# Clearing the routed-row buffer of the first expert layer batch by batch, in place of eight counted pads

## The chip, the cores and the metric

The kernel runs on one core of one Trainium2 chip. The metric is the device time of one execution in microseconds (us), the median of several runs. Lower is better.

## The reference

A small two-layer transformer on `x` (16 batches of 112 rows of 256) with a context `ctx` (16 x 375 x 256). Cut to what matters here:

```python
x = x + xattn0(layernorm(x), ctx)        # 16 heads of 16, self and cross
x = x + ffn0(layernorm(x))               # 8 experts, each row goes to one
x = x + xattn1(ctx, ctx, layernorm(x))   # one head of 256
x = x + ffn1(layernorm(x))               # 16 experts, capacity 112

def ffn0(x):                             # x: 1792 rows
    e = argmax(x @ Wr + br)              # the row's expert
    return relu(x @ W1[e] + b1[e]) @ W2[e] + b2[e]
```

## The kernel before, in words

The program has four phases, each a block in which the five engines run their own instruction streams; at the end of a block all engines meet at a barrier (line 227 is the line the profile gives it). The change lies in the first phase, `attention0`, and in what it hands to the second, `ffn0`.

`attention0` is a software pipeline over the 16 batches, written out as 21 steps (`unrolled_steps`, b = 0 to 20). In step b it prepares queries and keys of batch b, finds score maxima of batch b-2, does logits, exponentials and values of batch b-3, and routes batch b-4: normalise (`r.stats`, `r.rstd` on POOL, `r.norm`), turn and score on PE, pick the expert (`r.choose`), count (`r.count` on PE), find each row's place (`r.place_rows`, `r.place_done` on DVE), and scatter the 112 rows to DRAM (`r.scatter`, an indirect DMA from POOL, line 1328). Steps 16 to 19 are the drain, in which no new batch comes in.

The rows go to `sorted0`, a DRAM tensor with a region of REGION = 1792 + 128 = 1920 rows for each of the 8 experts; a row is 257 words (1028 bytes), 256 of data and the row's number. `ffn0` later reads tiles of 128 rows from each region (lines 1450 to 1457). The last tile of an expert is only partly full, so rows behind the last real one must hold an empty row: zeros, and the number N = 1792, which the later scatter drops. `g_.empty` is an SBUF tile of such rows, filled by POOL early on.

In the kernel before, those empty rows are written in the drain. PE sums the counts of batches 0 to 13 (`total(b - 5)`, line 1018), DVE adds the start of each region (`nexts_i`, line 864), and SP then reads each expert's place from `nexts_i` and writes 352 empty rows from there on (`pad`, lines 302 to 309; five in step 18 and three in step 19). POOL waits for all eight pads and then scatters batches 14 and 15 one after the other, both in step 19 (lines 524 to 528); step 18 has no scatter.

What sets the order around the change: every engine runs its stream in the order written, and a wait holds all that stands behind it on that engine. On SP a step is: `load_context(b + 1)` (lines 347, 348), then a wait for `high_done` (line 404), then 12 copies of query and key parts into `k_stack` and `q_stack` (lines 340, 367), the spill of the transposed context (383) and an expert's weights (362). On ACT the rows of maxima go into `q_stack` by a DMA of their own (`maxima_out`, line 565), and PE waits for it before `first_logits` (line 988). On POOL a step is: `r.rstd(b - 4)` (lines 1377, 1379), `ln(b + 1)`, `add_c(b - 2)`, the splitting of queries and keys, and at its end the scatter. On DVE the end of step 18 is `r.stats` of batch 15 (lines 1370, 1373), then `r.place_rows` and `r.place_done` of batch 14 (line 1318). In step 19 `r.norm` of batch 15 (line 1387) waits for `r.rstd` of batch 15, and from it hang turn, score, choice, count, place and scatter of batch 15, and `lay_out` on DVE.

`keep_busy` (line 149) issues matmuls whose result nobody reads. Each call of `times` is seen as `2 x times` matmul records. In step 19 there is one of 4 ahead of the count (line 1199) and one of 24 at the very end (line 1211), the last work of PE in the phase.

Of the kernel before, what the change touches and what calls it, by code (L numbers as in the profile page):

```python
# [10 lines left out]
I32 = mybir.dt.int32  # L11
# [211 lines left out]
def attention0(nc, a, g_):  # L223
# [3 lines left out]
    with ExitStack() as phase:  # L227
# [58 lines left out]
        r = router0(nc, g_, phase, bank[4], lambda n: bank[3 if n.c >= LATE else 5][0:T, 0:E0])  # L286
        bias_rows = r.rows[0][0:3, 0:D]
        bias_turned = r.rows[1][0:3, 0:D].rearrange("r (a n) -> r a n", a=2)
        nexts_i = sb("nexts_i", [1, E0], I32)

        def slot(k, n):
            return w_p[0:1, k // 6, k // 2 % 3, k % 2, 0:n]

        sizes = dict(tile_no=TILES, edges=ROW_TILES, regions=E0, one_row=E0, taken=E0, tiles_of=E0, tiles_to=E0,
                     owner=TILES, start=TILES, local=TILES, inside=TILES, offset=TILES)
        table = {name: slot(k, n) for k, (name, n) in enumerate(sizes.items())}
        passed = k_rest[0:1, 0, 0:TILES * E0].rearrange("t (j e) -> t j e", e=E0)
        ends = k_rest[0:1, 1, 0:TILES * E0].rearrange("t (j e) -> t j e", e=E0)
        over = k_rest[0:1, 0, 2 * P:2 * P + E0 * ROW_TILES].rearrange("t (e r) -> t e r", e=E0)
        PAD = P + 2 * T  # L300

        def pad(engine, experts):

            engine.wait_ge(s["nexts_ready"], 1)
            empty = g_.empty[0:PAD // 4, :].rearrange("p (o n) -> p o n", o=1).broadcast_to((PAD // 4, 4, ROW0))
            for e in experts:
                at = engine.value_load(nexts_i[0:1, e:e + 1], min_val=0, max_val=E0 * REGION - PAD)
                places = g_.sorted0[bass.ds(at, PAD), :].rearrange("(o p) n -> p o n", o=4)
                engine.dma_start(places, empty).then_inc(s["padded"], 16)

        s = {n: sem(n) for n in """consts wk_loaded w_loaded wv_loaded w_made bias_made bias_mm bias_ready x0_loaded x1_loaded x2_loaded x3_loaded x5_loaded bias_loaded out_loaded o_loaded sides_made sides_ready others_ready
            g_limit g_exp gate_step inv_gate_ready bv_mix bv_mm bv_t c_mm c_ready
            ln_stats_ready ln_mv_ready ln_eps_ready ln_rstd_ready xn_ready xc_ready
# [1 line left out]
            high_done rest_done mid_done low_done scored max_done msplit mt_mm mt_ready  # L315
            logits_mm exp_done pv_done pv_out turned_mm inverted scaled mixed_made mixed_mm mixed_ready wo_mm x1_ready
            dve_turns pool_turns sp_turns
            table_made totals nexts_ready padded table_step b1_mm b1_made""".split()}
        s_spill = [sem(f"ct_spilled{p}") for p in range(2)]
        s_ctx = [sem(f"ctx_loaded{p}") for p in range(2)]  # L320
        s_stack = [sem(f"stack_ready{p}") for p in range(3)]
        s_mr = [sem(f"max_ready{p}") for p in range(2)]
# [20 lines left out]
        def _(sp):  # L343
# [30 lines left out]
            def load_sides():  # L374
# [2 lines left out]
                sp.wait_ge(s["sides_made"], 3)  # L377
                load_side(0)

            def spill(b):  # L380
                sp.wait_ge(s["ct_ready"], b.count(2, 2))
                sp.sem_inc(s["sp_turns"], 1)
                sp.dma_start(g_.ct_dram[b.at()].rearrange("o p a n -> p (o a) n"), ct[b.parity][:, :, :]).then_inc(s_spill[b.parity], 16)

            def step(b):
                if (b + 1).real() and b.c != 1:

                    if b.c >= 1:
                        sp.wait_ge(s["ct_mm"], b.count())
                        sp.sem_inc(s["sp_turns"], 1)  # L390
                    load_context(b + 1)
                if b.c == 0:
                    sp.dma_start(xs[:, 2, :], a["x"][2]).then_inc(s["x2_loaded"], 16)
                    load_sides()
                    sp.wait_ge(s["ct_mm"], 1)
                    sp.sem_inc(s["sp_turns"], 1)
                    load_context(b + 2)
                    spill(b)
                if b.c == 3:
                    load_rows(FEW, B, "x5_loaded")  # L400
                if b.real():
                    if (b - 3).real():
                        sp.wait_ge(s["logits_mm"], (b - 3).count(16, 16))
                    sp.wait_ge(s["high_done"], b.count(6, 5))
                    copy_queries(sp, b, 0)
                    sp.wait_ge(s["high_done"], b.count(6, 6))
                    copy_keys(b, 0)
                    sp.wait_ge(s["low_done"], b.count(2, 1))
                    copy_queries(sp, b, 1)
                    copy_queries(sp, b, 2)  # L410
                    sp.wait_ge(s["mid_done"], b.count(2, 2))
                    copy_keys(b, 1)
                    sp.wait_ge(s["low_done"], b.count(2, 2))
                    copy_keys(b, 2)
                    if b.c > 0:
                        spill(b)
                    if b.c == 1:
                        load_side(1)
                        load_side(2)
                if b.c == 0:  # L420
                    load_rows(3, FEW, "x3_loaded")
                if FIRST <= b.c < FIRST + E0:
                    load_expert(b - FIRST)
                if b.c == FIRST + E0:

                    sp.wait_ge(r.own["emptied"], 2)
                    sp.dma_start(g_.sorted0[E0 * REGION:E0 * REGION + P, :], g_.empty[:, :]).then_inc(g_.s_zero, 16)
# [5 lines left out]
            def load_later(b):  # L433
                if b.c == B + 1:
                    sp.wait_ge(s["logits_mm"], 16 * (B - 2))
                    sp.wait_ge(s_mr[(B - 2) % 2], 16 * (1 + (B - 2) // 2))
                    load_down(0, E0 // 2)
                    sp.wait_ge(s["logits_mm"], 16 * (B - 1))
                    sp.wait_ge(s_mr[(B - 1) % 2], 16 * (1 + (B - 1) // 2))
                    load_down(E0 // 2, E0)  # L440
                if b.c == 4:
                    for b_, n in ((g_.bq, "L1_xattn_bq"), (g_.bv, "L1_xattn_bv")):
                        for k in range(2):
                            sp.dma_start(b_[:, k:k + 1], a[n][k * P:(k + 1) * P].rearrange("(p o) -> p o", o=1)).then_inc(g_.s_biases, 16)
                    sp.dma_start(g_.row[:, :], a["L1_xattn_bo"].rearrange("(o n) -> o n", o=1).broadcast_to((T, D))).then_inc(g_.s_biases, 16)
                    sp.dma_start(g_.wg[:, :, :], a["L1_ffn_Wg"].rearrange("(k p) e -> p k e", p=P)).then_inc(g_.s_biases, 16)
                    sp.dma_start(g_.b1_rows, a["L0_ffn_b1"].rearrange("e (f p) -> (e f) p", p=P)).then_inc(g_.s_b1, 16)
                if b.c == B + 2:
                    pad(sp, range(0, 5))
                if b.c == B + 3:  # L450
                    sp.wait_ge(s["logits_mm"], 16 * B)
                    pad(sp, range(5, E0))

            def whole_step(b):
                step(b)
# [9 lines left out]
        def _(pool):  # L465
# [34 lines left out]
            def step(b):  # L500
# [16 lines left out]
                        nc.gpsimd.tensor_tensor(parts[b.parity][:, 2, :, :], rest[:, :, :],  # L517
                                                parts[b.parity][:, 1, :, :], ALU.subtract).then_inc(s["low_done"], 1)
                if b.c == B + 1:
                    for name, step_, count in (("tile_no", 1, TILES), ("edges", P, ROW_TILES), ("regions", REGION, E0)):  # L520
                        nc.gpsimd.iota(table[name], [[step_, count]], base=0, channel_multiplier=0,
                                       allow_small_or_imprecise_dtypes=True).then_inc(s["table_made"], 1)
                    nc.gpsimd.memset(table["one_row"], 1.0).then_inc(s["table_made"], 1)
                if b.c == B + 3:
                    pool.wait_ge(s["padded"], 16 * E0)
                    r.scatter(pool, b - 5, r.rows, g_.sorted0, E0 * REGION)
                if (b - 4).real() and b.c != B + 2:
                    r.scatter(pool, b - 4, r.rows, g_.sorted0, E0 * REGION)

            unrolled_steps(pool, step)  # L530
# [116 lines left out]
        def _(dve):  # L647
# [79 lines left out]
            def lay_out():  # L727
# [3 lines left out]
                    pattern = "t (o e) -> t o e" if rows else "t (j o) -> t j o"  # L731
                    return table[name].rearrange(pattern, o=1).broadcast_to(to)

                dve.wait_ge(s["totals"], 2)
                vec.tensor_copy(table["taken"], bank[7][0:1, 0:E0]).then_inc(step, 1)
                dve.wait_ge(step, 1)
                vec.tensor_tensor(over, wide("taken", False, (1, E0, ROW_TILES)), wide("edges", True, (1, E0, ROW_TILES)),
# [43 lines left out]
            def step(b):  # L781
# [73 lines left out]
                if b.c == B + 2:  # L855
# [2 lines left out]
                    r.place_done(b - 4)  # L858
                    dve.wait_ge(s["b1_mm"], 1)
                    nc.vector.tensor_copy(g_.b1[:, :, :], bank[0][:, 0:E0 * (F0 // P)].rearrange("p (e f) -> p e f", e=E0)).then_inc(s["b1_made"], 1)  # L860
                if b.c == B + 1:
                    dve.wait_ge(s["table_made"], 4)
                    dve.wait_ge(s["totals"], 1)
                    nc.vector.tensor_tensor(nexts_i[:, :], bank[2][0:1, 0:E0], table["regions"], ALU.add).then_inc(s["nexts_ready"], 1)
                if b.c == B + 3:
                    lay_out()

# [3 lines left out]
        def _(pe):  # L871
# [93 lines left out]
            def total(n):  # L965

                pe.wait_ge(r.s["placing"], n.count(3, 1))
                to = bank[7 if n.c == B - 1 else 2]
                nc.tensor.matmul(to[0:1, 0:E0], r.ones[:, 0:1], g_.acc[1 - n.parity][:, :], start=True, stop=True).then_inc(s["totals"], 1)

            def turn_context(b, h):
                for c, (lo, keys) in enumerate(CHUNKS):
# [19 lines left out]
            def slots(b):  # L992
# [22 lines left out]
                    first_logits(n)  # L1015
                if n.c == B - 1:
                    keys(2, 4)
                    total(b - 5)
                    for k in range(0, 12, 2):
                        sums(k, k + 2)  # L1020
                        keys(k + 4, k + 6)
# [87 lines left out]
            def step(b):  # L1109
# [22 lines left out]
                if (b - 3).real():  # L1132
                    turn(b - 3, 0)
                    turn(b - 3, 1)
                    if b.c == B + 2:
                        pe.wait_ge(s["nexts_ready"], 1)
                    if b.c > B:
                        g_.keep_busy(bank[2], 7 if b.c == B + 1 else 2)
                if (b - 1).real():
# [1043 lines left out]
```

## Time and profile before

| | |
|---|---|
| median of 3 runs | 738.21 us (737.65 to 738.25) |
| the profiled execution's own time | 740.62 us |
| its span in the profile | 738.6 us |
| PE busy | 705.9 us (96%) |
| DVE busy | 424.5 us (57%) |
| ACT busy | 333.4 us (45%) |
| POOL busy | 216.1 us (29%) |
| moved by DMA | 129.04 MB in 100390 packets |

PE is the matrix engine (PEld its weight loads), DVE the vector engine, ACT the scalar engine, POOL the engine that also issues indirect DMAs, SP the engine that issues most plain DMAs (SPq is its queue of instructions; POOLq and ACTq likewise). The profile gives the start and length of each instruction, how long its engine had been idle before it and which event ended that. The granted clock of PE is 1.00 at 2.4 GHz and 0.50 at 1.2 GHz. The drain lies at 352 to 408 us of the span; `ffn0` follows to 504, and the two other phases after that.

### The profile page before, as it was taken

The page shows a single profiled execution, that of the slowest core. Times are in us where ns is not written, and L with a number is a line of the kernel's source. Part 1 is how long each engine was busy: PE and PEld are TensorE (multiplying, and loading weights), DVE is VectorE, ACT ScalarE, POOL GpSimd, SP SyncE. Part 2 cuts the span into 40 slices and gives each one's busy share as a digit, 9 for nine tenths or more (in the row PEclk, how much of TensorE's full clock was granted, in tenths as well). Part 3 has the DMA queues.
Part 4 walks back from the last instruction along what each step waited for, and adds up shares of the span by engine and source line. Part 5 has one row for each costly group of instructions (what it writes and reads, how often), then busy time and mean ns, then how long its engine had stood idle before and what let it go on. Part 6 is the DMA issues. An engine that isn't in the chain of part 4 may idle for free. (4 is left out here: it accounts for less than half of the span.)

```text
span 738.6 us, 19554 instructions
## 1 busy us (share of the span) xinstructions
PE 705.9 (96%) x6813; PEld 577.8 (78%) x6814; DVE 424.5 (57%) x1269; ACT 333.4 (45%) x885; POOL 216.1 (29%) x359
## 2 busy tenths in 40 slices
PE   7889999999999999999899899998999989999997
PEld 6657777777777777777678898887888878898996
DVE  3866788777887777887764223313688861111111
ACT  3346566666666666675561243332555540101010
POOL 3222133331333322323121033332455531111111
PEclk9999999999999999999999999999999999999999
DMA  7974465444665345653545579924666624899960
GB/s 215 221 167 114 120 159 149 105 127 132 176 179 133 111 133 162 179 136 96 156 143 152 171 220 272 280 78 133 185 213 206 207 86 126 277 342 339 334 235 18
DMA packets 100390, 129.04 MB, mean 175 GB/s; under 512 B 23362, under 2 KB 85547, under 8 KB 100176
## 3 DMA queue, kind: packets, MB, share of 16 engines
q1 hardware_dynamic: 92960, 117.19, 54.0%
q0 software_dynamic: 3824, 8.46, 3.6%
q10 hardware_dynamic: 3520, 2.27, 1.1%
q8 instruction: 50, 0.82, 0.5%
q14 instruction: 36, 0.29, 0.1%
HBM read 74.68 MB, written 24.80 MB: 135 GB/s over the span
## 5 line engine op out<-in xcount | busy, mean ns | idle before, releaser
L791 DVE TENSOR_REDUCE neg_max<-psum 112x2 f32<-112x750 f32 x128 | 119.5, 933 | 16.0 <-PE psum L926 13.8
L580 ACT ACTIVATE probs<-psum 112x448 f32<-112x448 f32 (+1 forms) x192 | 100.2, 543 | 34.3 <-PE psum L946 29.1
L946 PEld LDWEIGHTS psum<-stacks 102*128 102x128 bf16 (+1 forms) x1024 | 62.6, 99 | 39.3 <-ACT probs L580 12.9
L946 PE MATMUL psum<-stacks 102*128 102x112 bf16 (+1 forms) x1024 | 79.8, 214 | 3.2 <-DMA stacks<-mt 2.1
L926 PE MATMUL psum<-stacks 96*128 96x487 bf16 (+1 forms) x256 | 74.5, 374 | 2.7 <-DMA stacks<-rings 1.8
L2132 PEld LDWEIGHTS psum<-e_xt,rings 128*128 128x128 f32 x512 | 70.8, 191 | 7.9 <-issue 1.6
L2145 PE MATMUL psum<-rings,e_hid 128*112 128x256 f32 x256 | 72.4, 380 | 0.0
L2132 PE MATMUL psum<-e_xt,rings 128*128 128x112 f32 x512 | 71.2, 273 | 0.4 <-ACT e_xt L2082 0.4
L2101 DVE TENSOR_SCALAR e_hid<-psum 128x448 f32<-128x448 f32 x16 | 10.0, 624 | 89.8 <-PE psum L2132 89.8
L2082 ACT COPY e_xt<-psum 128x224 f32<-128x224 f32 x16 | 5.5, 346 | 101.8 <-PE psum L2121 101.8
L961 PE MATMUL psum<-probs,rings 128*32 128x112 f32 (+2 forms) x1536 | 50.9, 264 | 0.0
L1531 ACT ACTIVATE t_hid<-psum,b 128x128 f32<-128x128 f32 x84 | 26.3, 364 | 49.6 <-PE psum L1604 49.6
L979 PE MATMUL psum<-rings 128*128 128x375 f32 x128 | 47.6, 494 | 1.1 <-issue 0.7
L792 DVE TENSOR_REDUCE neg_max<-psum 112x2 f32<-112x224 f32 x128 | 48.6, 380 | 0.0
L149 PE MATMUL psum<-ident 128*128 128x128 f32 x304 | 42.4, 296 | 4.4 <-POOL ident L478 2.1
L1604 PEld LDWEIGHTS psum<-t_xt,t_w 128*128 128x128 f32 x336 | 40.3, 192 | 6.8 <-issue 5.0
L1604 PE MATMUL psum<-t_xt,t_w 128*128 128x128 f32 x336 | 41.4, 276 | 4.2 <-issue 3.3
L149 PEld LDWEIGHTS psum<-ident 128*128 128x128 f32 x304 | 39.5, 209 | 4.7 <-issue 2.8
L2067 POOL DMA_INDIRECT out<-e_y,e_index x16 | 15.2, 952 | 94.8 <-DVE e_y L2109 68.3
L1503 POOL DMA_INDIRECT made<-t_y,t_index x21 | 23.3, 1111 | 58.5 <-issue 45.7
L961 PEld LDWEIGHTS psum<-probs,rings 128*32 128x32 f32 (+2 forms) x1536 | 36.2, 110 | 4.6 <-ACT probs L580 0.2
L1617 PE MATMUL psum<-stacks,t_hid 128*128 x168 | 39.6, 379 | 0.0
(232 smaller groups left out, 1419.6 us busy)
## 6 DMA issues: line engine op xcount, KB each, us to landing
rings<-in_L_ffn_w SPq DMA_DIRECT2D x32, 1024.0 KB, 7.8
stacks<-rings SPq DMA_DIRECT2D x96, 243.5 KB
ct_dram<-rings SPq DMA_DIRECT2D x16, 375.0 KB, 4.7
a_ct<-ct_dram SPq DMA_DIRECT2D x16, 375.0 KB, 4.4
a_ctx<-in_ctx SPq DMA_DIRECT2D x16, 375.0 KB
stacks<-q_parts SPq DMA_DIRECT2D x96, 56.0 KB
rings<-in_ctx SPq DMA_DIRECT2D x16, 256.0 KB
w<-in_L_ffn_W SPq DMA_DIRECT2D x8, 512.0 KB, 6.0
```

The source lines that it names most:

```text
L149: nc.tensor.matmul(to[:, 0:P], g.ident[:, :], g.ident[:, :], start=True, stop=True)
L580: nc.scalar.activation(probs[k % PROBS][0:keys, :, :], src, ACT.Exp, scale=DH ** -0.5).then_inc(s["exp_done"], 1)
L791: nc.vector.tensor_reduce(neg_max[:, 0, h:h + 2], psum[0:T, pair:pair + 2, 0:S], AX, ALU.max, negate=True)
L792: nc.vector.tensor_reduce(neg_max[:, 1, h:h + 2], psum[0:T, pair:pair + 2, S:KV], AX, ALU.max, negate=True).then_inc(s["max_done"], 1)
L926: last = nc.tensor.matmul(bank[side(n) + 2 - 2 * (k % 2) + j][0:rows, 0:KV], q_flat[n.third][0:QK, h * T:h * T + rows], k_stack[n.third][0 ...
L946: last = nc.tensor.matmul(key_bank(n, k)[0:wide, j * T:(j + 1) * T], k_flat[n.third][:, first:first + wide], q_stack[n.third][:, h, :], st ...
L961: last = nc.tensor.matmul(bank[6 + g // 2][32 * j:32 * j + 32, col:col + T], v[n.parity][0:keys, chunk, h, :], probs[k % PROBS][0:keys, j, ...
L979: last = nc.tensor.matmul(bank[home(b) + (0, 3)[h]][:, 0:S], w_p[:, a_, 2, h, :], ct[b.parity][:, a_, :], start=(a_ == 0), stop=(a_ == 1))
L1604: last = nc.tensor.matmul(up_bank(j, f)[:, f % 2 * P:(f % 2 + 1) * P], w1_now[j.parity][:, k, f * P:(f + 1) * P], xt2[j.parity][:, k, :], ...
L1617: last = nc.tensor.matmul(bank[6 + n.parity][:, 0:D], hid[n.parity][:, f, :], w2[:, bass.ds(e, 1), f, :].rearrange("p o d -> p (o d)"), st ...
L2132: last = nc.tensor.matmul(bank[2 * e.parity + f // 4][:, f % 4 * C1:(f % 4 + 1) * C1], g.ring1[e.quarter][:, k, f * P:(f + 1) * P], xt[e.p ...
L2145: last = nc.tensor.matmul(bank[6 + n.parity][0:C1, 0:D], hid[n.parity][:, f, :], g.ring2[n.quarter][:, f, :], start=(f == 0), stop=(f == K ...
```

## The change

Every row of every region that could hold a routed row is cleared in steps spread over the phase. `clear(n)` writes rows n x 112 to (n + 1) x 112 of all 8 regions by one DMA of SP: 112 partitions x 8 rows of 1028 bytes, 896 pieces, 0.92 MB. Since the counts up to batch n are at most (n + 1) x 112, batch n can only land in rows that clears 0 to n cover. SP issues clear(b - 2) in steps 3 to 17 right behind the load of the next context, and clear(0) too in step 3: 16 clears, 14.7 MB. POOL's scatter of batch n waits for clear(n). The eight pads, `nexts_i`, the first `total` and their waits go, and POOL scatters batch 14 in step 18 and batch 15 in step 19. The diff, cut to its core:

```diff
-        PAD = P + 2 * T
-
-        def pad(engine, experts):
-
-            engine.wait_ge(s["nexts_ready"], 1)
-            empty = g_.empty[0:PAD // 4, :].rearrange("p (o n) -> p o n", o=1).broadcast_to((PAD // 4, 4, ROW0))
-            for e in experts:
-                at = engine.value_load(nexts_i[0:1, e:e + 1], min_val=0, max_val=E0 * REGION - PAD)
-                places = g_.sorted0[bass.ds(at, PAD), :].rearrange("(o p) n -> p o n", o=4)
-                engine.dma_start(places, empty).then_inc(s["padded"], 16)
...
+        s_clear = [sem(f"clear{p}") for p in range(4)]
...
+            def clear(n):
+                regions = g_.sorted0[0:E0 * REGION, :].rearrange("(e r) n -> r e n", e=E0)[n.c * T:(n.c + 1) * T]
+                empty = g_.empty[0:T, :].rearrange("t (o n) -> t o n", o=1).broadcast_to((T, E0, ROW0))
+                sp.dma_start(regions, empty).then_inc(s_clear[n.quarter], 16)
...
+                if (b - 3).real() and b.c <= B + 1:
+                    sp.wait_ge(s_mr[(b - 3).parity], (b - 3).turn(16, 16))
+                    if b.c == 3:
+                        sp.wait_ge(r.own["emptied"], 2)
+                        clear(b - 3)
+                    clear(b - 2)
...
-                if b.c == B + 2:
-                    pad(sp, range(0, 5))
-                if b.c == B + 3:
-                    sp.wait_ge(s["logits_mm"], 16 * B)
-                    pad(sp, range(5, E0))
...
-                if b.c == B + 3:
-                    pool.wait_ge(s["padded"], 16 * E0)
-                    r.scatter(pool, b - 5, r.rows, g_.sorted0, E0 * REGION)
-                if (b - 4).real() and b.c != B + 2:
+                if (b - 4).real():
+                    pool.wait_ge(s_clear[b.quarter], (b - 4).turn(16, 16, 4))
                     r.scatter(pool, b - 4, r.rows, g_.sorted0, E0 * REGION)
...
-                dve.wait_ge(s["totals"], 2)
+                dve.wait_ge(s["table_made"], 3)
+                dve.wait_ge(s["totals"], 1)
...
-                if b.c == B + 1:
-                    dve.wait_ge(s["table_made"], 4)
-                    dve.wait_ge(s["totals"], 1)
-                    nc.vector.tensor_tensor(nexts_i[:, :], bank[2][0:1, 0:E0], table["regions"], ALU.add).then_inc(s["nexts_ready"], 1)
...
-                    total(b - 5)
...
-                    if b.c == B + 2:
-                        pe.wait_ge(s["nexts_ready"], 1)
```

The rest of the diff drops the `regions` row of a table (one of three iota instructions of POOL in step 17) and lets `total` write to one bank only.

## Rows read from the trace of the kernel before

**Rows 1.** Windows of the phase: busy us of each engine, granted clock, DMA share, GB/s

```profile
62.00:66.00 4.00, 4.00 (x20) 3.18 (x19) 2.62 (x8) 1.50 (x5) 1.44 (x3) 1.00 0.04 10
227.80:250.40 22.60, 22.49 (x281) 17.03 (x280) 18.24 (x50) 14.44 (x34) 7.13 (x10) 1.00 0.53 147
243.00:245.00 2.00, 2.00 (x12) 1.68 (x11) 1.45 (x6) 0.91 (x2) 0.21 (x2) 1.00 0.07 18
394.00:396.00 2.00, 2.00 (x17) 1.86 (x16) 1.48 (x8) 0.00 (x0) 0.62 (x2) 1.00 0.74 219
```

**Rows 2.** Timeline of one full step: start, length, instruction, idle before and what ended it

```profile
227.75 0.39 PEld L946 LDWEIGHTS psum<-stacks 102*128 102x128 bf16 x7 [0.22 <-issue]
...
238.51 0.42 SPq L348 DMA_DIRECT2D rings<-in_ctx  x1
...
241.72 0.74 ACTq L565 DMA_DIRECT2D stacks<-mt  x1
...
243.62 0.59 ACT L612 COPY rings<-psum 128x512 f32<-128x512 f32 x1 [1.93 <-PE psum L1044]
```

**Rows 3.** Waits of SP's queue, 80 to 350 us: total, times, longest

```profile
SPq L404 <- ACT q_parts L637: 134.0, 12, 12.8
```

**Rows 4.** Length of each issue by line, ns min/median/max: line 1466 and line 565

```profile
L1466 SPq DMA_DIRECT2D sorted<-empty x14: 567/570/1016, 430.1 to 479.3; - x14
...
L565 ACTq DMA_DIRECT2D stacks<-mt x16: 743/762/1377, 42.8 to 375.4; - x16
```

**Rows 5.** Timeline of the drain, a scatter in its usual place ahead of POOL's next pair

```profile
381.76 0.16 DVE L1318 TENSOR_TENSOR r_place_i<-r_place,r_start 112x1 int32<-112x1 f32 x1
...
382.82 0.99 POOL L1328 DMA_INDIRECT sorted<-r_rows,r_place_i  x1 [5.22 <-DVE r_place_i L1318]
...
383.39 12.54 SPq L309 DMA_DIRECT2D sorted<-empty  x8
...
383.85 0.20 POOL L1377 TENSOR_TENSOR r_deviation<-r_mv,eps 112x1 f32<-112x1 f32 x1
```

**Rows 6.** Timeline of the drain, batches 14 and 15

```profile
395.31 0.19 POOL L1377 TENSOR_TENSOR r_deviation<-r_mv,eps 112x1 f32<-112x1 f32 x1 [10.61 <-DVE r_mv L1373]
...
395.58 0.16 DVE L1318 TENSOR_TENSOR r_place_i<-r_place,r_start 112x1 int32<-112x1 f32 x1
...
396.19 0.41 DVE L1387 TENSOR_SCALAR r_rows<-xs,r_mv,r_deviation 112x256 f32<-112x256 f32 x1 [0.35 <-POOL r_deviation L1379]
...
397.92 1.14 PE L149 MATMUL psum<-ident 128*128 128x128 f32 x8
...
399.86 7.25 PE L149 MATMUL psum<-ident 128*128 128x128 f32 x48
400.01 0.16 DVE L1318 TENSOR_TENSOR r_place_i<-r_place,r_start 112x1 int32<-112x1 f32 x1
...
402.13 0.99 POOL L1328 DMA_INDIRECT sorted<-r_rows,r_place_i  x1 [5.98 <-DMA sorted<-empty]
...
403.42 0.94 POOL L1328 DMA_INDIRECT sorted<-r_rows,r_place_i  x1 [0.30 <-issue]
...
408.30 3.14 PE L149 MATMUL psum<-ident 128*128 128x128 f32 x26 [1.19 <-PEq L227]
```

**Rows 7.** Landing of the scatters of batch 14, then of batch 15 (line 1328)

```profile
DMA to landing us min/median/max: 2.6/2.6/2.6
...
DMA to landing us min/median/max: 4.4/4.4/4.4
```

**Rows 8.** POOL's sequencer at the first barrier (line 227)

```profile
L227 POOLq COMPARE_BRANCH  x1: 38/38/38, 407.9 to 407.9; - x1
```

**Rows 9.** Windows of the drain: the granted clock is the third figure from the end

```profile
400.00:402.00 2.00, 2.00 (x11) 2.00 (x12) 1.79 (x8) 0.00 (x0) 0.00 (x0) 0.56 0.03 9
402.00:404.00 2.00, 2.00 (x13) 2.00 (x12) 1.07 (x7) 0.00 (x0) 1.56 (x2) 0.58 0.16 45
```

**Rows 10.** Timeline, PE's first work behind the next barrier (line 1447)

```profile
503.82 2.47 PE L149 MATMUL psum<-ident 128*128 128x128 f32 x20 [0.42 <-PEq L1447]
```

More of the change, by code:

```diff
@@ L288, in attention0 @@
         bias_turned = r.rows[1][0:3, 0:D].rearrange("r (a n) -> r a n", a=2)
-        nexts_i = sb("nexts_i", [1, E0], I32)
         def slot(k, n):
             return w_p[0:1, k // 6, k // 2 % 3, k % 2, 0:n]
-        sizes = dict(tile_no=TILES, edges=ROW_TILES, regions=E0, one_row=E0, taken=E0, tiles_of=E0, tiles_to=E0,
+        sizes = dict(tile_no=TILES, edges=ROW_TILES, one_row=E0, taken=E0, tiles_of=E0, tiles_to=E0,
                      owner=TILES, start=TILES, local=TILES, inside=TILES, offset=TILES)
@@ L317, in attention0 @@
             dve_turns pool_turns sp_turns
-            table_made totals nexts_ready padded table_step b1_mm b1_made""".split()}
+            table_made totals table_step b1_mm b1_made""".split()}
         s_spill = [sem(f"ct_spilled{p}") for p in range(2)]
+        s_clear = [sem(f"clear{p}") for p in range(4)]
         s_ctx = [sem(f"ctx_loaded{p}") for p in range(2)]
@@ L519, in step @@
                 if b.c == B + 1:
-                    for name, step_, count in (("tile_no", 1, TILES), ("edges", P, ROW_TILES), ("regions", REGION, E0)):
+                    for name, step_, count in (("tile_no", 1, TILES), ("edges", P, ROW_TILES)):
                         nc.gpsimd.iota(table[name], [[step_, count]], base=0, channel_multiplier=0,
@@ L967, in total @@
                 pe.wait_ge(r.s["placing"], n.count(3, 1))
-                to = bank[7 if n.c == B - 1 else 2]
-                nc.tensor.matmul(to[0:1, 0:E0], r.ones[:, 0:1], g_.acc[1 - n.parity][:, :], start=True, stop=True).then_inc(s["totals"], 1)
+                nc.tensor.matmul(bank[7][0:1, 0:E0], r.ones[:, 0:1], g_.acc[1 - n.parity][:, :], start=True, stop=True).then_inc(s["totals"], 1)
             def turn_context(b, h):
```

## The prediction, made before the changed kernel ran

> **What bounds the kernel now.** I read the page first, then windows of single steps, then the waits, then the timeline around the drain. In a full step PE is busy 22.49 of 22.60 us at the full clock, and every other engine less [rows 1]: the full steps go by PE's work, and an edit on SP, POOL or the DMA queues costs there only what reaches PE. The drain is different. The change sits there too, so I followed what ends the phase. POOL's sequencer leaves its last wait at 407.9 us [rows 8]. Its last scatter starts at 403.42 and lands 4.4 us later, at 407.8 [rows 6, 7], so this scatter is the last arrival at the barrier. PE's filler of 24 ends at 399.86 + 7.25 = 407.11 and PE starts again at 408.30, 1.19 us later [rows 6]. At the barrier behind `ffn0`, where PE comes last, it starts 0.42 us after its own end [rows 10]. So PE has about 0.8 us in hand now and is the next to bound. What comes after the barrier is unchanged and starts from it; I carry any shift of the barrier to the end one for one.
>
> **Part 1, the pads go.** Eight issues over 12.54 us [rows 5] go from SP. Today POOL idles 5.98 us until the pads land, then issues scatter 14 at 402.13 and scatter 15 at 403.42 [rows 6]. Place 15 is ready at 400.01 + 0.16 = 400.17. A scatter usually starts 0.90 us after its place is written (381.76 + 0.16 to 382.82 [rows 5]), so scatter 15 could start at 401.07: the pads hold it 2.35 us. This is the gain in sight. It can't all be had, since PE's filler is in the way at 407.11: the next phase could start at 407.11 + 0.42 = 407.53, 0.77 us earlier than 408.30. `total` for batches 0 to 13 (one tiny matmul), the `nexts_i` add on DVE and one iota on POOL go as well. They sit in stretches of step 18 in which exponentials on ACT pace the loop, and in front of POOL's 5.22 us of idle time [rows 5]; I cost them at nothing. Were that cover gone, each is an instruction of at most 0.2 us, as the adds and places in these rows.
>
> **Part 2, scatter 14 moves to the end of step 18.** This is the step I take to decide the case. POOL executes in order. In the kernel before, its next work behind step 18's start is the pair for batch 15 (deviation and power, lines 1377 and 1379), which starts at 395.31, as soon as its input is there, and lets the norm of batch 15 start at 396.19 [rows 6]. Now scatter 14 stands ahead of that pair, and it waits for place 14, written by DVE only at 395.58 + 0.16 = 395.74, behind the statistics of batch 15. So:
> - scatter 14 starts at 395.74 + 0.90 = 396.64 and holds POOL 0.99 us, to 397.63.
> - The pair follows 0.04 us behind (383.81 to 383.85 [rows 5]), at 397.67 in place of 395.31: 2.36 us late.
> - Norm of batch 15 starts at 398.55, and from it hang turn, score, choice, count, place: place 15 is written at 400.17 + 2.36 = 402.53.
> - Scatter 15 starts at 402.53 + 0.90 = 403.43. It stood at 403.42. The whole 2.35 us that the pads gave back are spent.
>
> Its landing takes between 2.6 us (scatter 14 today, with nothing of its kind before it) and 4.4 us (scatter 15 today, right behind another) [rows 7]. I take 3; POOL is then free at 406.4, at most 407.8, and stops being the last. `lay_out` on DVE moves by 2.36 us too. It is over before 404 today [rows 9], so before 406.4 then.
>
> **Part 3, PE behind that.** PE does nothing useful while it waits for norm 15; the filler of 24 starts at 399.86 + 2.36 = 402.22. How long it takes is a matter of clock. At full clock 26 such records take 3.14 us [rows 6], 0.121 each, so 48 take 5.8 us. Today they take 7.25, since the granted clock is 0.56 and 0.58 over 400 to 404 [rows 9]: half rate for 1.76 + 1.68 = 3.4 us, from about 400.2 to 403.7, after PE had little to do around the waits for batch 15. Those waits grow. If the fall comes at the same time, it meets the filler of 8 ahead of the count (397.92 + 2.36 = 400.28, 1.14 us at full clock, about 2.2 at half), which delays the count by 0.8 us, and the filler of 24 runs from 403.0 nearly all at full clock, to about 409.1. If it comes as late as it does now relative to the filler, the filler ends at 402.22 + 7.25 = 409.47. With no loss at all it would end at 408.0. I take 409.2. PE then starts the next phase at 409.2 + 0.42 = 409.6, against 408.30: **+1.3 us**, with +0.1 and +1.6 as ends of this term.
>
> **Part 4, sixteen clears in the steps.** A clear is 0.92 MB. SP issues it behind the context load, at 238.93 in the step shown [rows 2], where it waits afterwards some 11 us (134.0 over 12 steps [rows 3]). Issue: 128 x 2 pieces take 0.57 us [rows 4]; in proportion 896 pieces are 2.0 us, at most; hidden in that wait. Transfer: the queues are busy until about 243 and then idle (share 0.07 [rows 1]); at the pads' 219 GB/s [rows 1] a clear takes 4.2 us, to about 247.6, before SP's next copies. Who could be hurt is the row of maxima that ACT sends at 241.72 [rows 2], which PE needs at 227.75 + 22.6 = 250.35. Even behind the whole clear, and with a landing of 2.6 us, it is there at 250.2. So nothing, but without much room. On this the Trainium skill (DMA: Bandwidth & Descriptors, Queues, rings and completion order) says that each DMA engine takes turns between the queue rows that have work; by that the maxima need not wait for the clear, and the term stays zero with more room. Step 3 has two clears, 8.4 us into a stretch that is idle today (62 to 66: share 0.04 [rows 1]). Between ACT's issue and PE's need lie 8.6 us in a full step [rows 2]; behind both clears the maxima would be there after 8.4 + 2.6 us, 2.4 late, once, if the order is strict. I take 0. The last two clears go out in steps 16 and 17, two steps ahead of their scatters, as all others. So POOL's new wait on each scatter costs no more than its own instruction.
>
> **Sum.** Pads -2.35, order on POOL +2.36, then PE's filler in place of the landing: the phase ends 1.3 us later. The profiled execution has 740.62 us for a span of 738.6, and would have 741.9; the median of the runs is 738.21, 2.41 us below it, and the shift goes there as it is: **739.5 us**. A measurement can tell 0.2%, here 1.48 us, so the forecast lies just inside "no difference", and its upper part outside.
>
> **Rivals.**
> 1. *No difference at all (chance 0.17).* The clock falls and recovers in PE's longer wait, the fillers run at full clock, and the barrier comes at 408.0 + 0.42: 738.3 us. For it: the loss today is 3.4 us of half rate, which could fit in the wait. Against it: the fall would have to come earlier than it did.
> 2. *Faster, 737.4 us (0.05).* POOL isn't held, because place 14 is written before the pair's input is there, or the scatter's wait doesn't block it. Then PE's filler, ending at 407.11, sets the barrier: -0.77 us. It decides if the pair for batch 15 still starts near 395.3. Against it: the pair's input is there by 395.31 and the place only at 395.74 [rows 6], 0.43 us the wrong way round, and POOL's stream has the scatter first.
> 3. *Slower by the clock, 740.7 to 741.5 us (0.12).* If half rate lasts twice as long, another 3.4 us of it cost 1.7 us beyond 409.5: PE starts at 411.6, +3.3 us; with half of that, +2.5. For it: idle PE time ahead of the filler grows by 2.36 us. The Trainium skill (TensorE: Matmul & The Clock Gate, HAM oscillation) warns of just this, that work behind a long idle stretch of PE starts at the lower rate; the drop at 400 us agrees with it, but it puts no number on this case that the rows don't.
> 4. *Slower by the steps (0.13).* A clear has 896 pieces, and if the queue takes them no faster than they are moved, SP's issue lasts as long as the transfers. The ACT issue at 241.72 varies from 743 to 1377 ns [rows 4], so the two do meet somewhere. ACT has 1.93 - 0.74 = 1.2 us in hand behind it [rows 2]. If it had to wait for SP's issue, that would cost PE something from a clear's issue of 3.95 us on (238.93 to 242.88, then 0.74, then 243.62). At 4.2 us it is 0.25 us a step, 14 steps, 742 us; at 5 us 1.05 a step, 753 us.
>
> **How the numbers follow.** The forecast has 0.50, and with the 0.03 left for what I don't see the rivals make up the rest. Of the forecast's range, +0.8 to +1.8 us, some 0.2 lies beyond 1.48. Slower: 0.20 + 0.12 + 0.13 + 0.01 = 0.46. Faster by over 0.2% needs a gain of 1.48, twice what PE's filler leaves: 0.03. No difference: 0.51. The range goes from the first rival less the runs' scatter, 738.0, to the third's end, 741.5, and leaves out the second and the fourth, 0.18.
>
> **What would show it.** In the profile of the changed kernel: line 1328 for batch 14 near 396.6 and line 1377 for batch 15 right behind it, idle time put down to the place of batch 14; norm of batch 15 near 398.5; scatter 15 near 403.4; PE the last at the barrier, with 0.42 us before its next work in place of 1.19. Steps still 22.6 us long, and the DMA share of 243 to 247 up from near nothing. I am wrong if steps are longer, if the ACT issue at line 565 is longer than before in the full steps, or if the pair of batch 15 comes first.

## The result, and the profile after

| | before | after |
|---|---|---|
| time, median (range) of the runs of one comparison | 737.5 us (734.15 to 739.3), 12 | 742.16 us (738.39 to 746.79), 12 |
| ratio, 95% interval | | 1.0059 [1.0040, 1.0077] |
| profiled execution, its span | 740.62, 738.6 us | 742.46, 740.5 us |
| moved by DMA | 129.04 MB, 100390 packets | 140.88 MB, 112078 packets |
| first phase ends, PE starts again | 408.30 us | 411.00 us |

The changed kernel is slower by 4.3 us (3.0 to 5.7 by the interval). The forecast was 739.5 us, +1.3, with a range up to 741.5: "slower", to which the prediction gave 0.46, came true, and by more than its range allowed.

The timeline of the drain in the changed kernel (start, length, instruction, idle before and what ended it); line 1304 is the place, 1314 the scatter, 1363 POOL's pair, 1373 the norm:

```profile
395.72 0.16 DVE L1304 TENSOR_TENSOR r_place_i<-r_place,r_start 112x1 int32<-112x1 f32 x1
396.78 0.99 POOL L1314 DMA_INDIRECT sorted<-r_rows,r_place_i  x1 [11.94 <-issue]
397.80 0.20 POOL L1363 TENSOR_TENSOR r_deviation<-r_mv,eps 112x1 f32<-112x1 f32 x1
398.68 0.41 DVE L1373 TENSOR_SCALAR r_rows<-xs,r_mv,r_deviation 112x256 f32<-112x256 f32 x1 [2.70 <-POOL r_deviation L1365]
...
399.14 0.41 PE L1380 MATMUL psum<-ident,r_rows 112*128 112x112 f32 x2 [2.92 <-DVE r_rows L1373]
...
400.40 2.05 PE L149 MATMUL psum<-ident 128*128 128x128 f32 x8
...
402.91 7.68 PE L149 MATMUL psum<-ident 128*128 128x128 f32 x48
403.06 0.16 DVE L1304 TENSOR_TENSOR r_place_i<-r_place,r_start 112x1 int32<-112x1 f32 x1
404.12 0.98 POOL L1314 DMA_INDIRECT sorted<-r_rows,r_place_i  x1 [5.48 <-issue]
...
411.00 3.14 PE L149 MATMUL psum<-ident 128*128 128x128 f32 x26 [0.42 <-PEq L227]
```

These answer to [rows 6]. Scatter 14 stands ahead of the pair, the norm of batch 15 moves from 396.19 to 398.68, and PE now is the last at the barrier: it starts 0.42 us after its filler's end at 402.91 + 7.68 = 410.59. POOL was done long before:

```profile
L227 POOLq COMPARE_BRANCH  x1: 38/38/38, 406.8 to 406.8; - x1
```

From the start of place 14 to the start of the next phase, which takes out where the execution stood by then, it is 408.30 - 395.58 = 12.72 us before and 411.00 - 395.72 = 15.28 us after: +2.56 us. The windows of the same stretch show the granted clock (third figure from the end) that the fillers met; they answer to [rows 9]:

```profile
396.00:398.00 2.00, 0.22 (x2) 0.03 (x1) 0.00 (x0) 0.00 (x0) 1.19 (x2) 1.00 0.00 0
398.00:400.00 2.00, 0.42 (x3) 0.21 (x3) 0.47 (x2) 0.34 (x1) 0.57 (x1) 1.00 0.19 58
400.00:402.00 2.00, 2.00 (x11) 2.00 (x12) 1.00 (x6) 0.00 (x0) 0.00 (x0) 0.61 0.00 0
402.00:404.00 2.00, 1.75 (x11) 1.64 (x10) 1.24 (x8) 0.00 (x0) 0.00 (x0) 0.50 0.00 0
404.00:406.00 2.00, 2.00 (x11) 2.00 (x11) 1.83 (x10) 0.00 (x0) 0.98 (x1) 0.50 0.16 48
406.00:408.00 2.00, 2.00 (x15) 2.00 (x14) 0.24 (x2) 0.00 (x0) 0.00 (x0) 0.69 0.03 9
```

At 0.61 of 2 us, half rate lasted 0.39 x 2 x 2 = 1.56 us, and so on: 1.56 + 2 + 2 + 1.24 = 6.8 us, where it had lasted 3.4 before [rows 9]. Ahead of the drop PE worked 0.22 us in the window at 396 us and 0.42 in the one at 398; in the kernel before those two windows, not shown so far, were:

```profile
396.00:398.00 2.00, 0.99 (x8) 0.70 (x8) 0.47 (x2) 0.35 (x1) 0.15 (x1) 1.00 0.75 228
398.00:400.00 2.00, 1.56 (x13) 1.26 (x13) 1.40 (x9) 0.00 (x0) 0.00 (x0) 1.00 0.54 164
```

Half rate followed there too, from about 400.2 us, though PE had worked 0.99 and 1.56 of 2 us.

Away from the drain, a full step is as long as it was, and the clears are cheap to issue. The window of one full step, then the clears' own line (ns min/median/max of the issue) and the landing:

```profile
229.60:252.20 22.60, 22.49 (x280) 17.05 (x279) 18.23 (x51) 14.42 (x34) 7.13 (x10) 1.00 0.67 188
```

```profile
L372 SPq DMA_DIRECT2D sorted<-empty x16: 333/396/2834, 54.9 to 357.5; - x16
...
DMA to landing us min/median/max: 6.7/7.7/14.8
```

Two small things are off elsewhere. Between ACT's sending of the maxima in step 3, the step of the two clears, and in step 4 lie 21.93 us before and 22.29 after ("the interval behind step 3" below). The maxima sent in step 3 reach PE late, at the start of step 4:

```profile
61.23 0.79 ACTq L558 DMA_DIRECT2D stacks<-mt  x1
...
69.52 0.42 PEld L936 LDWEIGHTS psum<-stacks 102*128 102x128 bf16 x8 [0.78 <-issue]
69.55 0.55 PE L936 MATMUL psum<-stacks 102*128 102x112 bf16 x8 [0.21 <-DMA stacks<-mt]
```

And the first step of `attention1`, a phase that the change doesn't touch, takes 518.16 - 512.88 = 5.28 us where it took 4.89. DVE waits 0.52 us between two of its own instructions, which before followed each other (512.09 and 512.66 in the trace of before):

```profile
512.88 0.55 DVE L1843 TENSOR_REDUCE a_neg_max<-psum 112x1 f32<-112x375 f32 x1 [1.90 <-PE psum L1910]
...
513.91 0.43 DVE L1811 BATCH_NORM_STATS2 a_stats<-xs 112x6 f32<-112x256 f32 x1
514.86 0.18 DVE L1814 BATCH_NORM_AGGREGATE a_mv<-a_stats 112x2 f32<-112x6 f32 x1 [0.52 <-DVE a_stats L1811]
...
518.16 0.55 DVE L1843 TENSOR_REDUCE a_neg_max<-psum 112x1 f32<-112x375 f32 x1 [1.70 <-PE psum L1910]
```

### The profile page after: what moved, and what is told of

It reads as the page before. It is cut to its first block and busy times, and to the rows that moved or that the text cites. A ratio compares the mean times of both kernels' runs of the same rounds, so it can differ in the third digit from the quotient of the medians.

```text
span 740.5 us, 19518 instructions
## 1 busy us (share of the span) xinstructions
PE 707.0 (95%) x6812; PEld 579.3 (78%) x6813; DVE 424.9 (57%) x1268; ACT 333.1 (45%) x885; POOL 215.0 (29%) x358
## 2 busy tenths in 40 slices
DMA packets 112078, 140.88 MB, mean 190 GB/s; under 512 B 23530, under 2 KB 97235, under 8 KB 111864
## 3 DMA queue, kind: packets, MB, share of 16 engines
q1 hardware_dynamic: 104648, 129.04, 59.6%
```

## The experiments

Theory after the traces: POOL's order delays batch 15 by 2.36 us, PE's longer wait brings longer half rate, and the filler of 24, now last, carries it to the barrier. Rivals: the clears' traffic or POOL's waits for them cost the time; or the filler's length alone does. Single executions come to place 14 up to 4.2 us apart (392.50 to 396.72), so drains are compared by the interval from the start of place 14 to the start of the next phase ("the drain" below), and times by ratios to the kernel before on the same chip. A ratio on record is not the quotient of the two medians (run 2 has 737.48 us against 739.89, which would be 0.9967, and a ratio of 0.9995), so differences are read from the ratios. For what single traces can't say, the half rate of a mean execution is worked out from the clocks of all runs, (1 - granted clock) x 2 x span; it counts the whole execution. The trace of before has 8.6 us of half rate in all, 3.4 of them in the drain, and that of after 12.0, 6.8 of them in the drain.

**1. The pair first.** The changed kernel, with scatter 14 put behind the pair for batch 15, in step 19.

```diff
-                if (b - 4).real():
+                if b.c == B + 3:
+                    pool.wait_ge(s_clear[(b - 5).quarter], (b - 5).turn(16, 16, 4))
+                    r.scatter(pool, b - 5, r.rows, g_.sorted0, E0 * REGION)
+                if (b - 4).real() and b.c != B + 2:
```

> The changed kernel with one thing put back: POOL has no scatter at the end of step 18; it first makes the deviation and power of batch 15, then scatters batches 14 and 15. Theory A (POOL's order and the clock behind it are the loss): norm of batch 15 back at about 396.3 us, scatter of batch 15 near 401.1, PE's filler ends near 407.1 and sets the barrier, next phase starts near 407.5, 3.5 us ahead of the changed kernel's 411.0; time 3 to 3.5 us below the changed kernel, at or 0.8 us below the kernel before. Theory B (the clears' traffic in the full steps is the loss): only the placement moves, the time stays 1.5 us or more above the kernel before.

740.91 us, ratio 1.0006 [0.9981, 1.0032]. In the same comparison the changed kernel stood at 1.0055 (run 3), so the order on POOL is worth 0.0049 of 738 us, some 3.6 of the 4.1 us by which run 3 is slower (each ratio with its own interval of 1.6 to 1.9 us either way; the means of the twelve runs each, 740.4 and 743.6 us, lie 3.2 apart). Its timeline:

```profile
395.34 0.19 POOL L1366 TENSOR_TENSOR r_deviation<-r_mv,eps 112x1 f32<-112x1 f32 x1 [10.62 <-DVE r_mv L1362]
...
396.22 0.41 DVE L1376 TENSOR_SCALAR r_rows<-xs,r_mv,r_deviation 112x256 f32<-112x256 f32 x1 [0.35 <-POOL r_deviation L1368]
...
396.67 0.99 POOL L1317 DMA_INDIRECT sorted<-r_rows,r_place_i  x1 [0.48 <-issue]
...
399.89 5.62 PE L149 MATMUL psum<-ident 128*128 128x128 f32 x48
401.09 0.95 POOL L1317 DMA_INDIRECT sorted<-r_rows,r_place_i  x1 [3.44 <-issue]
...
405.94 3.14 PE L149 MATMUL psum<-ident 128*128 128x128 f32 x26 [0.42 <-PEq L227]
```

The norm is back at 396.22 and scatter 15 starts at 401.09, as Part 1 had worked out for a kernel without pads (401.07). In this execution there was no half rate in the drain: 48 records took 5.62 us, and the drain 10.33 us.

**2. The clears alone.** The kernel before, pads and all, with the same sixteen clears sent to a spare DRAM tensor.

```diff
+        g.spare0 = dram("spare0", (E0 * REGION + P, ROW0))
...
+                if (b - 3).real() and b.c <= B + 1:
+                    sp.wait_ge(s_mr[(b - 3).parity], (b - 3).turn(16, 16))
+                    if b.c == 3:
+                        sp.wait_ge(r.own["emptied"], 2)
+                        clear(b - 3)
+                    clear(b - 2)
```

> The kernel before, pads and all, plus the 16 clears at their places in SP's stream, written to a DRAM tensor nobody reads, with no wait of POOL on them (SP waits for them at the end of the phase). Theory A: same as the kernel before within 0.2%, scatter of batch 15 still near 403.4 us. Theory B: 1.5 to 4 us slower than the kernel before, with PE's waits in full steps or in step 3 grown.

737.48 us, ratio 0.9995 [0.9971, 1.0018]: the 14.7 MB of traffic and their issues cost nothing that can be told from zero, and by the interval at most 1.3 us. A traffic theory for the 4.3 us falls. The drain took 405.00 - 392.50 = 12.50 us, with 3.4 us of half rate as in before, and the interval behind step 3 was 22.10 us, +0.17. POOL doesn't wait for the clears in this run, so it says nothing on those waits; the trace of after does. Each of its first twelve scatters starts as long after its place is written as the same scatter before, 6.2 to 6.7 us, and the last four 0.89 to 0.90 us after. No scatter waited for a clear.

**3. The changed kernel again**, unchanged, in the same comparison.

> The changed kernel unedited, for a second trace and a second set of times on the chip that runs the others. Theory A: 2.5 to 3.5 us above the kernel before, next phase starts near 411 us if half rate lasts 6.8 us again, near 409.5 if it lasts 3.4. Theory B: the same median of about 4.4 us more, of which less than 3 lie in the drain.

742.96 us, ratio 1.0055 [1.0034, 1.0077]. The drain took 408.63 - 393.26 = 15.37 us; half rate lasted 0.2 + 1 + 1 + 1 + 0.22 in units of 2 us, again 6.8 us:

```profile
396.00:398.00 2.00, 0.88 (x5) 0.67 (x5) 0.47 (x2) 0.35 (x1) 0.18 (x1) 0.90 0.11 33
398.00:400.00 2.00, 2.00 (x11) 2.00 (x11) 1.00 (x6) 0.00 (x0) 0.00 (x0) 0.50 0.00 0
400.00:402.00 2.00, 1.75 (x10) 1.64 (x10) 1.32 (x9) 0.00 (x0) 0.01 (x1) 0.50 0.00 0
402.00:404.00 2.00, 2.00 (x12) 2.00 (x11) 1.83 (x10) 0.00 (x0) 0.98 (x1) 0.50 0.18 55
404.00:406.00 2.00, 2.00 (x18) 2.00 (x18) 0.15 (x1) 0.00 (x0) 0.00 (x0) 0.89 0.01 3
```

**4. The pair first, and a shorter last filler** (10 in place of 24, on top of experiment 1).

```diff
-                        g_.keep_busy(bank[4], 24)
+                        g_.keep_busy(bank[4], 10)
```

> As the version with POOL's pair first, and PE's last filler cut from 24 to 10 (20 records instead of 48; it computes nothing that is read). Theory A: POOL's landing of the scatter of batch 15 sets the barrier at about 404.5 to 405.5 us, the next phase starts 2 to 3 us earlier than with 24; the time falls by that, unless the clock of PE drops at the start of the next phase and takes 1.7 us of it back. Theory B: same shift, but from a level 1.5 us or more above the kernel before.

737.6 us, ratio 0.9954 [0.9933, 0.9976], faster than both kernels by the interval. The drain took 406.04 - 396.62 = 9.42 us, though half rate lasted 6.8 us here too:

```profile
400.99 4.64 PE L149 MATMUL psum<-ident 128*128 128x128 f32 x20
...
402.19 0.94 POOL L1317 DMA_INDIRECT sorted<-r_rows,r_place_i  x1 [3.52 <-issue]
...
406.04 3.61 PE L149 MATMUL psum<-ident 128*128 128x128 f32 x26 [0.42 <-PEq L227]
```

PE is the last even here, but by little: its 20 records end at 405.63, and the scatter lands 2.6 us after its start, at 404.8. So the filler's length decides how much of a half rate reaches the barrier: 20 records at half rate overrun the landing by 0.8 us, 48 in after by 3.8 (410.59 against 406.8).

**5 and 6. The shorter filler alone**, on the kernel before and on the changed kernel (the same edit).

> The kernel before with PE's last filler cut from 24 to 10 and nothing else. Theory A (before, POOL's landing at 407.8 us is the last arrival, PE the next): no gain, within 0.2% of the kernel before; POOL last at the barrier, next phase still starts near 408.3. Rival (PE's filler was the bound before too, or a shorter filler pays by itself): 0.3% faster or more.

> The changed kernel with PE's last filler cut from 24 to 10. Theory A: scatter of batch 15 starts near 404 us as in the changed kernel and lands near 406.7; PE's 20 records end at 405.4 (full rate) to 407.6 (half); next phase starts at 407 to 408, 3 us ahead of the changed kernel's 411.0; the time comes to the kernel before or 1 us above. Rival (the loss is the late scatter itself): the next phase stays at 409 or later and the time 0.4% above the kernel before.

Before with 10: 740.51 us, 1.0025 [0.9999, 1.0052]. Its drain was shorter, 403.78 - 392.63 = 11.15 us against 12.72, since scatter 15 landed 2.6 us after its start where it took 4.4 in before and 4.0 in run 2. But PE stood idle 2.77 us ahead of the next phase, and the filler there ran at half rate for a part, 4.77 us in place of 3.14, which takes back the 1.57 us. The clocks of all runs agree: 14.0 us of half rate in a mean execution against 8.6 in the kernel before.

```profile
400.70 0.94 POOL L1328 DMA_INDIRECT sorted<-r_rows,r_place_i  x1 [0.30 <-issue]
403.78 4.77 PE L149 MATMUL psum<-ident 128*128 128x128 f32 x26 [2.77 <-PEq L227]
```

The changed kernel with 10: 738.95 us, 1.0013 [0.9987, 1.0038], drain 11.29 us against 15.28. Against the changed kernel's 1.0059, from another comparison, that is 3.4 us less, and the two intervals don't overlap: the filler carried most of the loss to the barrier, as the theory has it. Half rate lasted 3.4 us in the drain of this execution (windows at 0.92, 0.50 and 0.73), though up to the filler it is the same code. The two edits are two ways to the same end: move PE's start forward, or shorten what PE still has to do.

**7. One clear a step**, on top of experiment 4: clear(b - 3) in steps 3 to 18, so that step 3 has one clear in place of two.

```diff
-                if (b - 3).real() and b.c <= B + 1:
-                    sp.wait_ge(s_mr[(b - 3).parity], (b - 3).turn(16, 16))
+                if (b - 3).real():
                     if b.c == 3:
                         sp.wait_ge(r.own["emptied"], 2)
-                        clear(b - 3)
-                    clear(b - 2)
+                    sp.wait_ge(s_mr[(b - 3).parity], (b - 3).turn(16, 16))
+                    clear(b - 3)
```

> Pair first and filler 10, as the version that was 0.46% faster than the kernel before, but clear(n) goes out one step later, one DMA in each step from 3 to 18, so that step 3 has one clear and not two. Theory A (two clears in step 3 delay ACT's row of maxima): PE's wait ahead of the first logits of batch 1 (0.8 to 1.4 us in three of four traces with two clears) is gone, time 0 to 1 us below that version. Rival (that wait is not the clears'): it stays.

735.84 us, 0.9978 [0.9954, 1.0002]. The interval behind step 3 was 21.93 us, as before, and PE no longer waits for those maxima. Over all traces: 21.92 or 21.93 in the six with one clear or none in step 3 (runs 5, 7, 8, 10, 11 and before), and 22.29, 21.92, 22.10, 22.43, 22.91, 21.95 and 22.15 in the seven with two (after, runs 1, 2, 3, 4, 6, 9), on average 22.25: the second clear costs between nothing and 1.0 us, 0.3 on average.

**8. A filler of 4**, otherwise as 7.

```diff
-                        g_.keep_busy(bank[4], 10)
+                        g_.keep_busy(bank[4], 4)
```

> As the one-clear-a-step version with PE's last filler cut further, from 10 to 4. Theory A: POOL's landing of scatter 15 is now last at the barrier; next phase starts 0.3 to 0.7 us earlier than with 10 where PE's clock was low, not earlier where it was full; time the same within 0.15%. If the clock falls more often in the next phase for want of filler, up to 1.7 us slower.

738.36 us, 1.0002 [0.9982, 1.0023]. The drain was no shorter (8.53 us against 8.73), since the last scatter ends it now, and the next phase's first filler took 5.89 us in place of 3.14. The times of the two can't be told apart by their intervals, but the clocks of the runs side with the trace: 15.3 us of half rate in a mean execution against 8.9 in run 7. So there are signs that the filler earns its place; it has only to end with the scatter.

**9. One DVE instruction put back** into the changed kernel, where the sum for the pads' addresses had been.

```diff
+                if b.c == B + 1:
+                    dve.wait_ge(s["table_made"], 3)
+                    nc.vector.tensor_copy(table["offset"][:, 0:E0], table["one_row"])
```

> The changed kernel with one small operation put back on VectorE in step 17, where the changed kernel had lost one (the sum for the clears' addresses); it copies 8 numbers and nobody waits for it. The first step of the next layer's attention took 4.89 us in each kernel that has such an operation and 5.28 us in each that has not. If the operations' places in VectorE's instruction stream make that difference, the step is back at 4.89 us (4.85 to 4.95) and the idle 0.5 us ahead of the variance there is gone. If the clears or their traffic make it, it stays at 5.28 us. The drain should show as in the changed kernel: 15.3 us from the start of placing 14 to the start of the next phase's filler, with half rate for 6.8 us, and step 3 at 22.3 to 22.5 us. Execution by itself: within 0.4 us of the changed kernel less 0.4, lost in the spread of single executions.

One execution, 738.4 us, so only its trace counts:

```profile
509.14 0.55 DVE L1846 TENSOR_REDUCE a_neg_max<-psum 112x1 f32<-112x375 f32 x1 [1.89 <-PE psum L1913]
...
510.17 0.43 DVE L1814 BATCH_NORM_STATS2 a_stats<-xs 112x6 f32<-112x256 f32 x1
510.74 0.18 DVE L1817 BATCH_NORM_AGGREGATE a_mv<-a_stats 112x2 f32<-112x6 f32 x1
...
514.04 0.55 DVE L1846 TENSOR_REDUCE a_neg_max<-psum 112x1 f32<-112x375 f32 x1 [1.70 <-PE psum L1913]
```

The stall is gone and the step takes 4.90 us. So an instruction that nobody waits for, 130 us earlier on the same engine, makes it: it is neither the clears nor the drain. The other 14 intervals gave some of it back (5.99 us in the tenth with the stall, 6.18 without), so that over the 15 intervals of the phase 86.47 us became 86.15, -0.32. The drain was as in the changed kernel: 407.59 - 392.55 = 15.04 us, with 6.8 us of half rate (windows at 0.59, 0.50, 0.50 and 0.71), the third trace of three.

**10. The same instruction in the kernel of experiment 7.**

> The kernel with one clear a step, the scatters behind the pair and the last filler at 10 multiplications, and with the same small operation on VectorE. If the place in the instruction stream is the cause: 4.89 us in the first step of the next layer's attention instead of 5.28, and the time 0.4 us under that of the kernel without it (735.8 us in its own comparison, ratio 0.9978 [0.9954, 1.0002]): about 735.4, ratio 0.997. If it is not: 5.28 us and ratio 0.9978 again.

735.35 us, 0.9976 [0.9955, 0.9998], and 4.89 us in that step. The ratio can't show 0.3 us, the trace does; the interval stands just below 1. Its drain took 401.87 - 393.07 = 8.80 us. Runs 4, 7 and 10, all with the pair first and a filler of 10, stand at 0.9954, 0.9978 and 0.9976, with intervals that overlap: this is the version to take, about 0.3% faster than the kernel before.

**11. A filler of 16** in the kernel of experiment 7.

> The kernel with one clear a step and the scatters behind the pair, with 16 multiplications in the last filler in place of 10 (and of the 24 of the kernel before). If the filler sets the end of the phase only where it lasts beyond the last scatter, 16 multiplications from about 396.7 us at half rate (0.43 us each after the 8 of the norm) take some 6 us and end about level with the last scatter's landing: no change in the interval from placing 14 to the next phase (8.7 us), and a higher mean clock than with 4 or 10. If the filler holds the phase as it did with 24, the interval grows by 1 us or more to 9.7. Ratio to before 0.997 to 0.999 in the first case, 0.999 to 1.001 in the second.

737.1 us, 0.999 [0.9969, 1.0011]. The drain took 404.60 - 396.06 = 8.54 us, with no half rate in this execution; the filler's end (400.31 + 3.84 = 404.15) and the scatter's landing (401.52 + 2.6 = 404.12) fall together. It can't be told apart from 10.

## Why the prediction was wrong in size

**Part 1 and Part 2 held.** Scatter 14 started 0.90 us after its place was written (395.88 to 396.78), held POOL 0.99 us, the pair followed at once, and the norm came 398.68 - 395.72 = 2.96 us after place 14 in place of 396.19 - 395.58 = 0.61: 2.35 us late against the 2.36 predicted. The landing took 2.6 us (404.12 to 406.8), not the 3 I took, and was not the last arrival either way. The 4.4 us of scatter 15 before, which I put down to the scatter right ahead of it, isn't explained by that: in run 5 it stands right behind another in the same way (0.30 us) and lands in 2.6. Experiment 1, which undoes only this, takes the ratio from 1.0055 to 1.0006.

**Part 3 is the step that failed.** It said that the filler of 24 "runs from 403.0 nearly all at full clock, to about 409.1". The first half of its case came true: half rate fell on the filler of 8 (2.05 us for 1.14) and put the filler of 24 at 402.91. But half rate then went on for 6.8 us in place of 3.4, in all three traces with this order and this filler (after, runs 3 and 9), and the filler took 7.68 us, to 410.59, where the prediction's 403.0 to 409.1 leave 6.1. By terms: norm +2.35, norm to filler +0.56 (4.23 against 3.67), filler +0.43 (7.68 against 7.25), barrier -0.77: +2.57 us, against +1.3 predicted and +1.6 as the upper end. I had carried the length of the half rate over from a kernel with a shorter wait, and the case that it grows stood apart as rival 3, which for a half rate twice as long gave +3.3 us. The measured drain lies between the two cases of that rival (+2.5 and +3.3 us), and 0.12 was too little for it. That PE would stand idle as it did (0.22 and 0.42 us of work in two windows, against 0.99 and 1.56) could be read from Part 2; how long the half rate would last could not be. That the longer wait is what lengthens it is likely and not shown: run 6 has the wait and 3.4 us, run 4 has not and 6.8. The clocks of all runs favour it, with 12.5, 12.1 and 14.4 us of half rate in a mean execution with scatter 14 ahead of the pair (after, runs 3 and 6) and 8.9 to 10.4 with the pair first and a filler of 10 or more (runs 1, 4, 7, 10, 11).

That rival rested also on the Trainium skill (TensorE: Matmul & The Clock Gate, HAM oscillation), that work behind a long idle stretch starts at the lower rate. The traces agree: the 8 records took 2.05 us in after and in runs 3 and 9 and 1.83 in run 6, against 1.14 in that of before, where half rate came only some 2 us later, without such a stretch ahead of it. They also show that it is no fixed price: half rate lasted 3.4 us in run 6, and with the pair first and a filler of 10 or more between nothing (runs 1 and 11) and 6.8 us (run 4).

**Part 4 held in the full steps and not in step 3.** Full steps stayed at 22.62 us. The issue takes 0.40 us, a fifth of the bound of 2.0, so rival 4 (the issue as long as the transfer) falls. The landing, 6.7 us at the least and 7.7 in the middle, fits the 4.2 + 2.6 that I had. In step 3 I took 0 between 0 and 2.4 us; the seven traces with two clears lie between 0 and 1.0, on average 0.3. I had weighed two ideas there, and neither fits as I used it. PE saw the maxima 8.3 us after ACT had sent them (61.23 to 69.55; 8.5 and 8.9 in runs 3 and 4, the other traces in which it waited for them), against 11.0 in strict order and 2.6 for a landing with nothing in the way. The second clear, sent 5.4 us before the maxima, landed after them, at 55.9 + 14.8 = 70.7 us, so the order isn't strict. The rule from the Trainium skill (DMA: Bandwidth & Descriptors, Queues, rings and completion order), that each DMA engine takes turns between the queue rows that have work, agrees with this; that the maxima need then not wait, which I had drawn from it, doesn't.

**What no step had:** 0.33 us in `attention1` (86.47 us against 86.14 over its 15 intervals) from one DVE instruction fewer. I had costed its removal at nothing.

Together 2.56 + 0.36 + 0.33 = 3.25 us of the 4.3 measured, inside its interval (3.0 to 5.7). The last 1 us isn't attributed. The runs' clocks don't point to more half rate than the traces have: 12.5 and 12.1 us in a mean execution of the changed kernel and 10.6, 8.6 and 8.6 in the kernel before, in its three comparisons of 35, 35 and 23 runs, are 1.5 to 3.9 us apart, and the two drains 3.4. A part may lie in `attention1`. Its 15 intervals took 86.11 to 86.16 us in the five traces with the DVE instruction and 86.47 to 86.61 in five of the eight without; in the other three (runs 3, 6 and 11: 87.92, 87.30 and 88.07) PE also waited for loads of `a_ctx`, which it does in no other trace. By the averages of the eight and of the five that is 0.85 us in place of the 0.33. Whether these waits have to do with the change or came by chance, three of eight traces against none of five can't say.

## What to carry to other kernels

When a wait is taken away, ask what stands behind the moved instruction on its in-order queue: here a scatter of 1 us, which waited for an operand that came 0.4 us after the pair's, held the pair that everything in the drain hung from. A filler that keeps a clock up belongs to the critical path as soon as it can end last: price it at half rate, and give it the length that ends with the last transfer and no more; one that ends too early can cost as much in the next phase (runs 5 and 8). The traffic of clearing everything at fixed places, one transfer a step, cost nothing that these runs can tell from zero; two such transfers in one step cost 0.3 us on average.

## What the runs showed that was not expected

- One short DVE instruction more or fewer 130 us earlier moved a stall of 0.52 us in or out of the same place of a later phase. All thirteen traces sort by it: 4.89 or 4.90 us with the instruction (before, runs 2, 5, 9, 10), 5.27 or 5.28 without (after, runs 1, 3, 4, 6, 7, 8, 11). Whether the instruction's place in the stream does it, and how, was not tried.
- A DMA of 896 pieces of 1028 bytes is issued in 0.40 us at the median, less than the 0.57 us of one with 256 pieces [rows 4]: the length of an issue doesn't go by the pieces.
- Half rate varied among kernels whose drains are the same up to the last filler: none and 6.8 us (runs 1 and 4), 3.4 and 6.8 (run 6 and the changed kernel), and 10.2 in run 8, from the drain into the next phase. A single trace says what half rate does to a chain of work, not how often it comes.
